# A depthwise-convolution stage on one Trainium2 core: other row counts for its bands and its transfers

## The chip, the cores and the metric

The kernel runs on one core of one Trainium2 chip. The time is device microseconds for one whole execution. The median of three runs of the kernel before is 13,051.52 us (13,051.22 to 13,052.03).

## The reference, cut to what matters

The input x has 4 images of 64 channels of 512 x 512 float32. Two residual layers, each on a group-normalised input, are computed. The second one splits the channels: the last 48 go through a 1x1 convolution, a 3x3 depthwise convolution, products of spectra of 8x8 patches and a channel norm; the first 16 (the *local branch*) go through two depthwise convolutions whose taps depend on the image:

```python
LOCAL = 16
def dynamic_local(x, w1, b1, w2, b2, k):
    pooled = x.mean((2, 3))
    h = relu(pooled @ w1.T + b1)
    kern = (h @ w2.T + b2).reshape(B, C, k, k)
    return depthwise_conv(x, kern, 'SAME')      # each image has its own taps
x1, x2 = x[:, :LOCAL], x[:, LOCAL:]
x1 = dynamic_local(x1, ..., 3)
x1 = dynamic_local(x1, ..., 5)
x2 = fsas(x2, ...)
return conv1x1(concatenate([x1, x2], axis=1), last_w, last_b)
```

## The kernel before, in words

The program has three stages, one after the other, with all engines joined between them. The first takes statistics of x and prepares constants. The second is the local branch: it computes the 16 local channels of every image, 64 *cells* (image, channel) in all, and stores them in a scratch tensor in HBM. The third and longest handles the other 48 channels row block by row block, reads the scratch tensor (`mixed`), and writes the output. The change touches the second stage alone.

**The tiling of the local branch.** One image channel is 512 rows of 512 values. Rows lie on partitions. `bands(H)` (line 127) cuts the 512 rows into NB = 5 bands and gives three row ranges for each: the rows stored (r0 to r1), the rows of the 3x3 result that the 5x5 needs (two more on each side, y0 to y1) and the rows of x that are loaded (one more on each side again, z0 to z1). `program` reads them as `BANDS`. So a band takes one load of z1 - z0 rows of 2 KB (line 672), and one store of r1 - r0 rows of 2 KB (line 663).

**The steps.** Two cells make a pair, so a pair has NSTEP = 10 steps, and the loop runs over 32 pairs: 320 steps. Step n of the pair handles band n % 5. In it:

- SP loads `xl[:, n % 2]` (line 672) once `z_low` of step n - 2 has released that half of the buffer (the wait on `l_z` ahead of it), then waits for the result of step n - 4 and stores it to scratch (line 663, LAG = 4). The SP queue holds loads and stores alternately and in this order.
- ScalarE, `z_high`: waits for the load, scales `xl` in place (line 698), and casts it to f16 (line 703); then `y1_high` of step n - 1 (line 709), an f16 copy of the 3x3 result.
- TensorE, `three`: 9 matmuls of 512 columns for the 3x3 (3 column taps, 3 products of high and low f16 parts each), then `five` of step n - 1: 15 matmuls for the 5x5. All go through the helper `split`, line 646. The stationary operand is a band matrix `T` that holds the taps.
- VectorE: `z_low` of step n (line 801), `y1_low` of step n - 1 (line 807), up to ten operations that build the next cell's `T_sum` (lines 781 and 783) or the split of it into `T_hi` and `T_lo` (lines 793 and 795), and `y2_out` of step n - 2 (line 816), which first waits until the store of two steps earlier has left `y2[:, n % 2]`.

`xl`, `z`, `y1` and `y2` each have two halves. The two transfers are:

```python
sp.dma_start(xl[0:z1 - z0, n % 2, :],
             x_rows[bass.ds(b * C + c2 * 2 + n // NB, 1), z0:z1, :]
             .rearrange("a r w -> (a r) w")).then_inc(l_in[n % 2], 16)
lagging(store_local, k, n, LAG, first)
...
sp.dma_start(y2_rows[bass.ds(k * 2 + n // NB, 1), r0:r1, :].rearrange("a r w -> (a r) w"),
             y2[0:r1 - r0, n % 2, :]).then_inc(l_st[n % 2], 16)
```

In the trace `y` stands for `y1` or `y2`: on lines 646, 807 and 709 it is `y1`, on lines 816 and 663 it is `y2`. After the last store has landed (the wait at the end of the SP block) the third stage begins, with a memset of `raw` on GpSimd (line 987).

Of the kernel before, what the change touches and what calls it, by code (L numbers as in the profile page):

```python
# [126 lines left out]
def bands(H):  # L127

    out = []
    n = -(-H // LB_ROWS)  # L130
    for i in range(n):
        r0, r1 = i * H // n, (i + 1) * H // n
        y0, y1 = max(0, r0 - 2), min(H, r1 + 2)
        z0, z1 = max(0, y0 - 1), min(H, y1 + 1)
        out.append(((r0, r1), (y0, y1), (z0, z1)))
    return out


def program(nc, t):
# [22 lines left out]
    HWID = W // 2  # L162
    RPG = PS // NFIN
    BANDS = bands(H)
    NB = len(BANDS)
    assert W == 512 and NPAIR % 8 == 0 and NST % 2 == 0 and NS1 == 16 and NBK == 3
# [1279 lines left out]
```

## Time and profile before

| | |
|---|---|
| median of three runs | 13,051.52 us |
| the profiled execution, its own time | 13,064.68 us |
| its span, first to last instruction | 13,062.8 us |
| first stage | 0 to 953 us |
| local branch, first load to the next stage's first memset | 953 to 3,544 us |
| third stage | from 3,544 us to the end |
| mean granted TensorE clock | 0.953 |

Times are us from the span's start. PE is TensorE's matmuls, PEld its weight loads, DVE is VectorE, ACT ScalarE, POOL GpSimd, SPq the queue of SyncE that issues DMAs. In a timeline a row has the start, the duration, the engine, the line and the operation, and in brackets how long the engine sat idle before it and what released it. In a table of groups, "busy us, mean ns" is followed by the idle time just before the group's instructions. The granted clock is 1.00 at 2.4 GHz and 0.50 at 1.2 GHz.

### The profile page before, as it was taken

The numbers are of one execution on the slowest core, as the hardware profiler recorded it, in microseconds if no ns is written. First come the engines' busy times: TensorE is split into PE (matmuls) and PEld (weight loads), VectorE is DVE, ScalarE is ACT, GpSimd is POOL, SyncE is SP. The second block draws the span as 40 slices with busy tenths as digits, with TensorE's granted clock in tenths as the row PEclk, the third lists the DMA queues.
The fourth block names the chain that finished last, engine by engine and source line by source line (L and its number), as shares of the span: only waits on it lengthen the run. The fifth ranks groups of instructions, "written<-read, shape, count | busy, mean of one in ns | idle before, by whom it ended". The sixth has DMA issues, their size and how long they took to land.

```text
span 13062.8 us, 447980 instructions
## 1 busy us (share of the span) xinstructions
PE 10027.7 (77%) x177420; PEld 7017.5 (54%) x177420; DVE 9675.9 (74%) x16014; ACT 6776.4 (52%) x11762; POOL 5515.0 (42%) x4371
## 2 busy tenths in 40 slices
PE   2107777777588888887888888788888878888888
PEld 2104444434366666665666666566666656666665
DVE  7875555555478888886888888688888867888887
ACT  1002222222266666665666666566666656666665
POOL 0000000000155666654555556465656645555665
PEclk9998888888799999998999999899999989999999
DMA  7851111111155555544555555455555545555554
GB/s 298 319 218 54 54 53 53 54 53 53 47 86 92 92 92 94 94 87 83 92 92 94 93 92 92 73 92 92 92 92 94 93 80 88 91 96 94 92 92 87
DMA packets 1552065, 1267.58 MB, mean 97 GB/s; under 512 B 41437, under 2 KB 1467864, under 8 KB 1535448
## 3 DMA queue, kind: packets, MB, share of 16 engines
q1 hardware_dynamic: 1551748, 1264.51, 45.8%
q8 instruction: 100, 1.64, 0.1%
q10 hardware_dynamic: 200, 1.29, 0.0%
q14 instruction: 17, 0.14, 0.0%
HBM read 930.10 MB, written 335.54 MB: 97 GB/s over the span
## 4 chain that ended last, share of the span: by engine, by line
PE 33%; DVE 18%; issue 10%; ACT 5%; POOL 3%; DMA 2%; SPq 1%; DVEq 1%; ACTq 0%; POOLq 0%
PE banks L1152 18%; DVE hidden_lo L1369 5%; PE banks L1187 5%; PE banks L1212 4%; PE banks L1144 4%; ACT hidden_hi L1274 4%; DVE ot L1364 3%; DVE prod L1376 3%; DVE var L1347 2%; DVE u_sum L1338 2%; DVE d L1342 2%; POOL band L1006 2%; DMA xa<-in_x_dram 2%; ACT kspec L1280 1%; PE banks L1201 1%
## 5 line engine op out<-in xcount | busy, mean ns | idle before, releaser
L1152 PE MATMUL banks<-hidden_lo,G_hi 101*128 101x64 f16 x36864 | 3551.8, 195 | 592.7 <-DVE hidden_lo L1369 352.6
L1152 PEld LDWEIGHTS banks<-hidden_lo,G_hi 101*128 101x128 f16 x36864 | 3356.8, 103 | 1070.4 <-DVE hidden_lo L1369 559.6
L1152 PE MATMUL banks<-hidden_hi,G_lo 101*128 101x64 f16 x36864 | 3537.6, 195 | 14.9 <-issue 14.9
L1152 PE MATMUL banks<-hidden_hi,G_hi 101*128 101x64 f16 x36864 | 3536.2, 195 | 0.0
L1152 PEld LDWEIGHTS banks<-hidden_hi,G_hi 101*128 101x128 f16 x36864 | 3363.9, 103 | 163.9 <-issue 163.9
L1152 PEld LDWEIGHTS banks<-hidden_hi,G_lo 101*128 101x128 f16 x36864 | 3363.4, 103 | 2.5 <-issue 2.5
L1369 DVE SCALAR_TENSOR_TENSOR hidden_lo<-banks,hidden_hi 100x576 f16<-100x576 f32 x4096 | 3020.3, 753 | 391.6 <-ACT hidden_hi L1274 380.2
L1274 ACT ACTIVATE hidden_hi<-banks 100x576 f16<-100x576 f32 x4096 | 2577.5, 649 | 775.5 <-PE banks L1144 770.8
L1006 POOL TENSOR_SCALAR band<-raw,in_a_cur 113x258 f32<-113x258 f32 x2560 | 2347.1, 940 | 241.5 <-DMA raw<-in_x_dram 123.7
L1144 PE MATMUL banks<-hid_cur_hi,wins_lo 49*128 49x144 f16 x16384 | 1726.7, 229 | 641.3 <-DVE d L1342 278.0
L1030 POOL TENSOR_SCALAR xa<-xa,a_cur,c_cur 128x2048 f32<-128x2048 f32 x256 | 525.1, 2051 | 3551.4 <-DMA xa<-in_x_dram 3551.4
L1376 DVE TENSOR_TENSOR prod<-banks,kspec 128x256 f32<-128x256 f32 x3072 | 1153.5, 417 | 1083.0 <-ACT kspec L1280 1081.6
L1144 PEld LDWEIGHTS banks<-hid_cur_hi,wins_lo 49*128 49x128 f16 x16384 | 803.6, 94 | 1843.9 <-issue 754.3
L1144 PE MATMUL banks<-hid_cur_lo,wins_hi 49*128 49x144 f16 x16384 | 1694.9, 225 | 0.0
L1144 PE MATMUL banks<-hid_cur_hi,wins_hi 49*128 49x144 f16 x16384 | 1694.8, 226 | 0.0
L1280 ACT COPY kspec<-banks 128x512 f32<-128x512 f32 x1536 | 900.8, 586 | 1465.7 <-PE banks L1152 1456.8
L987 POOL MEMSET raw<- 113x2580 f32 x1 | 2.3, 2253 | 3541.6 <-POOLq L650 3541.6
L1287 ACT ACTIVATE vpix<-banks 64x512 f32<-64x512 f32 x1536 | 907.6, 591 | 946.1 <-PE banks L1152 937.3
L1212 PE MATMUL banks<-mixed,final_w 128*128 128x512 f32 x2048 | 1161.0, 651 | 94.1 <-DVE ot L1364 55.4
L1334 DVE TENSOR_TENSOR wins_lo<-band,wins_hi 113x800 f16<-113x800 f32 x1024 | 944.1, 985 | 100.9 <-ACT wins_hi L1270 100.9
L698 ACT ACTIVATE xl<-xl,taps 108x512 f32<-108x512 f32 (+3 forms) x320 | 260.2, 813 | 1453.4 <-DMA xl<-in_x_dram 1444.2
L1270 ACT CAST wins_hi<-band 113x800 f16<-113x800 f32 x1024 | 903.1, 883 | 169.3 <-POOL band L1006 169.3
(202 smaller groups left out, 17889.4 us busy)
## 6 DMA issues: line engine op xcount, KB each, us to landing
xs<-in_x_dram SPq DMA_DIRECT2D x128, 2048.0 KB, 7.4
xa<-in_x_dram SPq DMA_DIRECT2D x512, 512.0 KB, 9.2
out_dram<-ot SPq DMA_DIRECT2D x512, 512.0 KB, 6.1
raw<-in_x_dram SPq DMA_DIRECT2D x496, 481.9 KB, 7.2
mixed<-local_scratch SPq DMA_DIRECT2D x512, 128.0 KB, 8.5
local_scratch<-y SPq DMA_DIRECT2D x192, 204.0 KB
xl<-in_x_dram SPq DMA_DIRECT2D x128, 216.0 KB
local_scratch<-y SPq DMA_DIRECT2D x128, 206.0 KB
```

What stands on the lines that cost most here:

```text
L1006: last = nc.gpsimd.tensor_scalar(band[:, r, :], raw[:, r, :], in_a_cur[:, :], None, ALU.mult)
L1144: last = nc.tensor.matmul(banks[:, s1_slot(m) + s, h * 256:h * 256 + 3 * NF], wins[g][rows, h * (HP // 2) + m, :], hid_cur[w][rows, :], st ...
L1152: last = nc.tensor.matmul(to, G[g][:, ch, columns], hidden[h][:, o, :], start=n == 0, stop=n == 2)
L1187: last = nc.tensor.matmul(banks[PX * s:PX * (s + 1), BU + n, :], K["inverse"][:, :], prod[:, s, :, :].rearrange("p i c -> p (i c)")[:, n * ...
L1212: nc.tensor.matmul(banks[:, BF[f], :], final_w[:, :, :].rearrange("p s c -> p (s c)"), mixed[:, f * RPG:(f + 1) * RPG, :].rearrange("p r x ...
L1270: nc.scalar.copy(window_at(0, i), window_of(i)).then_inc(wins_hi, 1)
L1274: nc.scalar.activation(hidden_at(0, m), hidden_from(m), ACT.Copy, scale=1 / HID_SCALE).then_inc(s1_act, 1)
L1280: nc.scalar.copy(kspec[:, q % 2, :, :], banks[:, q % 2 * 2 + 1, :].rearrange("p (c o) -> p o c", o=PW)).then_inc(qk_act, 1)
L1287: last = nc.scalar.activation(by_patch(vpix[PX * s:PX * (s + 1), :, r * VB:(r + 1) * VB]), from_bank(banks[0:PX, r % 2 * 2:r % 2 * 2 + 2, ...
L1334: v.tensor_tensor(window_at(1, i), window_of(i), window_at(0, i), ALU.subtract).then_inc(wins_lo, 1)
L1369: v.scalar_tensor_tensor(hidden_at(1, m), hidden_from(m), 1 / HID_SCALE, hidden_at(0, m), ALU.mult, ALU.subtract).then_inc(s1_dve, 1)
L1376: last = v.tensor_tensor(by_patch(prod[:, s, :, q * QKB:(q + 1) * QKB]), from_bank(banks[:, q % 2 * 2, :], s), from_copy(kspec[:, q % 2, : ...
```

## The change

Only `bands` is changed. It gives another list of row ranges for H = 512; everything else reads them from it.

```diff
     n = -(-H // LB_ROWS)
-    for i in range(n):
-        r0, r1 = i * H // n, (i + 1) * H // n
+    mid = H // n // 16 * 16
+    ends = [(H - (n - 2) * mid) // 2 + i * mid for i in range(n - 1)]
+    for r0, r1 in zip([0] + ends, ends + [H]):
         y0, y1 = max(0, r0 - 2), min(H, r1 + 2)
         z0, z1 = max(0, y0 - 1), min(H, y1 + 1)
-        out.append(((r0, r1), (y0, y1), (z0, z1)))
+        rows = -(-(z1 - z0) // 16) * 16
+        z0 = min(z0, H - rows)
+        out.append(((r0, r1), (y0, y1), (z0, z0 + rows)))
     return out
```

| band | 0 | 1 | 2 | 3 | 4 | sum |
|---|---|---|---|---|---|---|
| rows loaded, before | 105 | 108 | 109 | 108 | 106 | 536 |
| rows loaded, after | 128 | 112 | 112 | 112 | 128 | 592 |
| rows of the 3x3 result, before | 104 | 106 | 107 | 106 | 105 | 528 |
| rows of the 3x3 result, after | 114 | 100 | 100 | 100 | 114 | 528 |
| rows stored, before | 102 | 102 | 103 | 102 | 103 | 512 |
| rows stored, after | 112 | 96 | 96 | 96 | 112 | 512 |

The number of bands, steps, matmuls and transfers stays as it is.

## Rows read from the trace of the kernel before

**Rows 1.** The page: mean busy tenths of the 16 DMA engines, 40 equal slices.

```profile
DMA  7851111111155555544555555455555545555554
```

**Rows 2.** A stretch inside the branch: busy us (instructions), clock, DMA share, GB/s.

```profile
core 0: us, PE busy (x) PEld busy (x) DVE busy (x) ACT busy (x) POOL busy (x), PEclk, DMA share, GB/s
1200.00:3400.00 2200.00, 1602.76 (x6575) 887.93 (x6574) 1118.58 (x2846) 543.56 (x822) 0.00 (x0) 0.85 0.17 54
```

**Rows 3.** Waits in the local branch: us in total, times, longest.

```profile
ACT xl L698 <- DMA xl<-in_x_dram: 1444.2, 140, 18.0
PE banks L646 <- DVE z_lo L801: 705.4, 128, 18.6
DVE y L816 <- DMA local_scratch<-y: 206.9, 99, 7.7
```

**Rows 4.** The tile xl: all runs of `z_low`, durations in ns, first and last start.

```profile
L801 DVE TENSOR_TENSOR z_lo<-xl,z_hi x320: 682/689/698, 966.3 to 3517.3; 108x512 f16<-108x512 f32 x64, 105x512 f16<-105x512 f32 x32, 109x512 f16<-109x512 f32 x32, 106x512 f16<-106x512 f32 x32
```

**Rows 5.** Groups by shape, 1200 to 3400 us: scaling of xl, first 3x3 matmuls.

```profile
L698 ACT ACTIVATE xl<-xl,taps 109x512 f32<-109x512 f32 x55 | 44.7, 813 | 815.5 <-DMA xl<-in_x_dram 815.5
L646 PE MATMUL banks<-z_lo,T_hi 109*107 109x512 f16 x165 | 106.6, 646 | 510.2 <-DVE z_lo L801 510.2
L646 PE MATMUL banks<-z_lo,T_hi 106*105 106x512 f16 x165 | 73.3, 445 | 87.1 <-DVE z_lo L801 87.1
```

**Rows 6.** SP's queue and ScalarE in order of time: one slow load.

```profile
2037.51 0.25 SPq L663 DMA_DIRECT2D local_scratch<-y  x1
2038.12 0.97 SPq L672 DMA_DIRECT2D xl<-in_x_dram  x1
2042.91 5.78 SPq L663 DMA_DIRECT2D local_scratch<-y  x1
2057.58 0.81 ACT L698 ACTIVATE xl<-xl,taps 109x512 f32<-109x512 f32 x1 [13.69 <-DMA xl<-in_x_dram]
```

**Rows 7.** Stretches with few transfers under way (columns as in rows 2).

```profile
3534.00:3541.00 7.00, 0.00 (x0) 0.00 (x0) 0.00 (x0) 0.00 (x0) 0.00 (x0) 0.50 0.06 22
...
953.00:956.00 3.00, 0.00 (x0) 0.00 (x0) 2.91 (x13) 0.00 (x0) 0.00 (x0) 1.00 0.42 145
```

**Rows 8.** The branch's first load, and ScalarE's `z_high` behind it.

```profile
952.97 27.84 SPq L672 DMA_DIRECT2D xl<-in_x_dram  x5
956.06 0.82 ACT L698 ACTIVATE xl<-xl,taps 105x512 f32<-105x512 f32 x1 [18.04 <-DMA xl<-in_x_dram]
956.91 0.62 ACT L703 CAST z_hi<-xl 105x512 f16<-105x512 f32 x1
```

**Rows 9.** TensorE: the branch's 1st and 13th matmul, and an unbroken stretch of 46.

```profile
967.26 0.64 PE L646 MATMUL banks<-z_lo,T_hi 105*104 105x512 f16 x1 [18.56 <-DVE z_lo L801]
...
972.39 0.58 PE L646 MATMUL banks<-z_lo,T_hi 108*106 108x512 f16 x1
...
1999.79 0.38 PE L646 MATMUL banks<-z_hi,T_lo 105*104 105x512 f16 x1
...
2009.52 0.38 PE L646 MATMUL banks<-y_hi,T_lo 104*102 104x512 f16 x1
```

**Rows 10.** VectorE in a step with ten operations on T_sum; ScalarE's `y1_high` after it.

```profile
2019.48 0.68 DVE L807 SCALAR_TENSOR_TENSOR y_lo<-banks,y_hi 106x512 f16<-106x512 f32 x1
2020.08 2.87 DVE L783 SCALAR_TENSOR_TENSOR T_sum<-diagonals,taps,T_sum 128x132 f32<-128x132 f32 x10
...
2023.47 0.69 DVE L801 TENSOR_TENSOR z_lo<-xl,z_hi 108x512 f16<-108x512 f32 x1
...
2023.74 0.60 ACT L709 ACTIVATE y_hi<-banks 107x512 f16<-107x512 f32 x1 [2.84 <-PE banks L646]
```

**Rows 11.** The end of the branch: the last result, the next stage's first memset.

```profile
3531.94 0.69 DVE L816 TENSOR_SCALAR y<-banks 103x512 f32<-103x512 f32 x1 [7.73 <-DMA local_scratch<-y]
3543.76 2.25 POOL L987 MEMSET raw<- 113x2580 f32 x1 [3541.59 <-POOLq L650]
```

**Rows 12.** The page's DMA issues: KB each, median us from issue to landing.

```profile
xa<-in_x_dram SPq DMA_DIRECT2D x512, 512.0 KB, 9.2
```

## The prediction, made before the changed kernel was run

> **What bounds the kernel now.** I read the page's slices first. Slices 1 to 3 are the first stage and 12 to 40 the third; 4 to 11 are the local branch, and there the 16 DMA engines are busy a tenth to a fifth on average [rows 1]. In a stretch inside the branch TensorE is busy 1603 of 2200 us, VectorE 1119, ScalarE 544, and only 54 GB/s move at a DMA share of 0.17, with a granted clock of 0.85 [rows 2]. So no engine is full and the DMA engines look idle. Yet the waits say that ScalarE stood 1444 us for the loads of `xl`, and TensorE 705 us for what ScalarE and VectorE make of them; VectorE also stood 207 us until a store had left `y2` [rows 3].
>
> Grouped by shape, the stall has an address. There are 55 of each band in 2200 us, so a cell of five steps takes about 40 us; the 320 `z_low` start in 3517.3 - 966.3 = 2551 us, 39.98 us for every five [rows 4]. ScalarE stood 815.5 / 55 = 14.8 us before each 109-row band, TensorE 510.2 / 55 = 9.3 us before it and 1.6 us before each 106-row one, and not at all before those of 105 and 108, which have no such row [rows 5]. A load of nearly the same size is slow or fast by its row count. The queue's rows show how slow: a store of 103 rows goes out at 2037.51, the load of 109 rows behind it at 2038.12, and ScalarE starts on it at 2057.58 [rows 6]: 212 rows of 2 KB in 20.1 us, 0.095 us per row. At the branch's end nothing but the last 103-row store is under way: 22 GB/s at a DMA share of 0.06, one sixteenth [rows 7]. That is one DMA engine, at 2048 B / 22 GB/s = 0.093 us per row. Against that, while the branch's first loads (105, then 108 rows) run, the share is 0.42 at 145 GB/s [rows 7], and 105 rows issued at 952.97 are in use at 956.06, 3.1 us later [rows 8].
>
> 105 rows use 15 engines, 108 use 12, 109 and 103 (both prime) 1, 106 use 2 and 102 use 6, if the number is the largest divisor up to 16. Then the one engine that every transfer uses gets per cell 7 + 9 + 109 + 9 + 53 = 187 rows of loads and 17 + 17 + 103 + 17 + 103 = 257 of stores, 444 rows x 0.093 = 41 us, against a cell of 40. This engine bounds the stage. A mean over 16 hides it. Two further marks: the store after the slow load holds SP's queue for 5.78 us instead of 0.25 [rows 6], and the matmuls after the long stall have a mean duration of 646 ns where unstalled ones have 380 [rows 5, 9].
>
> The Trainium skill ("DMA: Bandwidth & Descriptors", the section on why a DMA increments its semaphore by 16) says that a transfer takes the largest number of engines up to 16 that divides the slowest dimension of both sides. By that rule the three new counts, which no row here shows, get 16 each; with the rows alone that is the reading above carried on. The trace agrees for 103 rows, with its 0.06.
>
> **The change, part by part.** *Transfers.* 128, 112 and 96 are multiples of 16. On 16 engines each gets (592 + 512) / 16 = 69 rows per cell, 6.4 us where it was 41. No row shows 112, 96 or 128 rows of 2 KB; the nearest, 105 rows on 15 engines, has 7 rows per engine and 3.1 us [rows 8]. The new ones have 6 to 8, so I take 3.1 us (0.1 more for 128 rows). The far end is 9.2 us, the median landing of the 512 KB loads of `xa` [rows 12]; the near end is 3.0. The 10% more bytes loaded cost nothing: DMA engines fall to about a quarter busy. *Matmuls.* Their number (24 a step) and width (512 columns) stay; the rows of operand and result change. Pitch is the same for 105*104 and 104*102: 45 intervals in 9.73 us, 0.2162 us [rows 9]. Row counts from 96 to 128 I cost at nothing; the weight loads, of at most 114 columns, run beside 512 columns. *ScalarE and VectorE* work along 512 or 132 values whatever the row count: `z_low` takes 682 to 698 ns over all four counts of rows [rows 4].
>
> **What is late next: TensorE.** 24 x 0.2162 = 5.19 us a step, 25.9 a cell. VectorE needs 1119 / 55 = 20.4 us a cell and ScalarE 9.9 [rows 2]. The order of VectorE's work could still hold it. With t the start of a step on TensorE, `three` is done at t + 8 x 0.216 + 0.38 = t + 2.1 [rows 9], `y1_low` can start at t + 2.75 after ScalarE's 0.60 [rows 10], and it, the ten T_sum operations and `y2_out` take 2023.47 - 2019.48 = 3.99 us, then `z_low` 0.69 [rows 10]: done at t + 7.4. VectorE's next `y1_low` can't start before t + 5.19 + 2.75 = 7.94. So it waits 0.5 us in such a step for TensorE, and this `z_low` is for the step that starts at t + 10.4. *Loads.* A load goes out at `z_low` of two steps earlier. Load, ScalarE's 1.47 [rows 8], `z_low` 0.69 and about 0.5 for issue and hand-over make one round in two steps, 10.38 us: a landing up to 7.7 us fits, 3.1 does with 4.6 to spare. *Stores.* `y2_out` must find its half free two steps later; with 3.1 us it does. SP's queue holds 2 issues of about 0.3 us a step.
>
> **The sum.** TensorE's first matmul starts at 967.26 as now, since it waits for the first T matrices. The first 13 run at 1.2 GHz, 0.43 us apart [rows 9]: 2.7 us more. Then 7680 x 0.2162 = 1660.4 us. TensorE ends at 2630.6 with its last 0.2, the last `y2_out` a microsecond later at 2631.6, the store lands by 2634.7. Today `y2_out` starts at 3531.94 and the next stage's memset at 3543.76 [rows 11]; of these 11.8 us the write of 103 rows on one engine takes 103 x 0.093 = 9.6, the operation 0.7, and 1.5 are issue and the start of the next stage. Now that memset starts at about 2636. The gain is 3543.8 - 2636 = 908 us. By parts, per cell of 40.0: TensorE's waits 510.2 / 55 + 87.1 / 55 = 10.9 us [rows 5]; what 40.0 - 25.9 - 10.9 leaves, 3.2 us, is matmuls at the lower clock, 15 at 0.21 more each; 14.1 x 64 = 902, and 5 to 6 at the end. The third stage reads the same scratch bytes and stays. The profiled execution took 13,064.7 us, so 12,157 by its own account; the median of the runs is 13.2 us lower, which gives 12,144. I say **12,145**. A measurement of this kernel can tell about 0.2% from no change, 26 us; the gain is 7%.
>
> **The rivals.**
>
> *The round of the loads binds.* If a load lands after 9.2 us as `xa` does [rows 12], a round is 11.84 us for two steps, 0.73 a step more than TensorE, 320 x 0.73 = 234 us: 12,379. From 7.7 us on it decides. For it: no row of these shapes. Against: the 3.1 us of the branch's first load [rows 8], and that `xa`'s figure belongs to twice the bytes with three other transfers queued beside it.
>
> *VectorE binds in part.* If hand-overs between engines cost 1.0 us more in a long step than the rows have, the three longest steps of a cell are each late by 0.5: 64 x 1.5 = 96 us, 12,241. For it: 79% busy, with slack of 0.5 in a long step. Against: two light steps follow, and TensorE runs 46 matmuls unbroken across steps [rows 9].
>
> *The new counts are split worse (slower).* If 112 and 96 rows went to one engine as 109 do, that engine had 1104 - 256 (the 128-row loads) + 16 = 864 rows a cell, 80.4 us: 64 x 40.4 = 2586 us more, 15,640. It decides from 430 rows a cell on the fullest engine, today's load. Between, say two engines for each, it is 440 rows and no change: the change would not do what it says. For it: no row has these counts. Against: today's six counts all fit the divisor reading.
>
> *TensorE is faster than its pitch.* The cell would then be VectorE's 20.4 us, 1306 us in all, 355 less: 11,790. The Trainium skill ("TensorE: Matmul & The Clock Gate", section "Back-to-back issue gap") gives about 131 ns a matmul as the sustained rate at 512 columns. By that rule this case would come about; the trace disagrees, with 0.2162 us over 45 intervals without a gap [rows 9].
>
> **How the numbers follow.** My forecast, TensorE-bound with small losses, 0.82; loads' round in part 0.07; VectorE in part 0.07; faster TensorE 0.01; split worse 0.02; no change 0.01. The range: 12,130 if landings and ends go better, since 7680 pitches are a floor; up to 12,245, which takes in VectorE's case and the part of the loads' case up to about 8.3 us of landing. The first, second and third cases are all faster: 0.97, same 0.01, slower 0.02.
>
> **What the profile after would show.** The local branch's stretch has clock 1.00, TensorE busy over 95%, and goes from 953 to about 2636 us. ScalarE's wait for `xl` is gone but for the first load; VectorE no longer waits for stores; ScalarE waits for TensorE in every step. All `z_low` start 5.19 us apart in the mean. No DMA issue of line 663 lasts over 1 us. Wrong would be: waits of TensorE on `z_low` in most steps (loads' round if ScalarE waits for DMA, VectorE if not), a pitch other than 0.216, or a third stage that is longer or shorter by over 20 us.

## The result

The changed kernel takes 12,146.97 us in the median of four runs (12,139.01 to 12,155.47), the kernel before 13,051.78 (13,051.22 to 13,052.72, four runs). The ratio is 0.9307, with a 95% interval of 0.9291 to 0.9323: 905 us or 6.9% less. The prediction was 12,145, with a range of 12,130 to 12,245.

The line numbers of the changed kernel are 3 higher from `bands` on: line 646 is now 649, 672 is 675, 663 is 666, 698 is 701, 801 is 804, 816 is 819, 987 is 990. First the page's slices of the changed kernel, TensorE, its clock and the DMA engines; a slice is now 303 us.

```profile
PE   1108999988888888788888887888888878888887
PEclk9999999989999999899999998999999989999999
DMA  7872333234555555455555554555555445555554
```

The local branch has shrunk from eight slices to about five and a half (4 to 9), and in them TensorE's digit is 8 or 9 while the DMA digit reads 2 or 3. The stage moves more in a microsecond now: the same transfers, with 10% more loaded, in less time. A stretch inside the branch, with the columns of [rows 2]:

```profile
1100.00:2600.00 1500.00, 1500.00 (x6936) 873.71 (x6935) 1188.52 (x3003) 554.98 (x868) 0.00 (x0) 1.00 0.30 87
```

TensorE is busy 1500 of 1500 us at a granted clock of 1.00, where it was 1603 of 2200 at 0.85 [rows 2]. The waits in the whole branch, from 953 to 2640 us, answer to [rows 3]:

```profile
ACT y_hi L712 <- PE banks L649: 1043.2, 319, 12.8
DVE y_lo L810 <- ACT y_hi L712: 285.5, 318, 1.9
DVE y L819 <- PE banks L649: 45.3, 65, 2.6
...
PE banks L649 <- DVE z_lo L804: 18.6, 1, 18.6
ACT xl L701 <- DMA xl<-in_x_dram: 18.2, 2, 17.7
```

ScalarE's 1444 us for loads have become 18, at the very start; TensorE's 705 are 18.6, once, before its first matmul. ScalarE and VectorE now wait for TensorE, and `y2_out` no longer waits for a store. The tile `xl` (the answer to [rows 4]) has all 320 `z_low` in 2619.5 - 967.8 = 1651.7 us, 25.89 a cell of five steps, and for the loads a time from issue to landing:

```profile
L804 DVE TENSOR_TENSOR z_lo<-xl,z_hi x320: 676/682/691, 967.8 to 2619.5; 112x512 f16<-112x512 f32 x96, 128x512 f16<-128x512 f32 x64
...
DMA to landing us min/median/max: 2.5/2.8/4.4
```

The ends, in order of time (compare [rows 9, 11]): TensorE's first matmul and its last, the last `y2_out`, the next stage's first memset.

```profile
968.78 0.65 PE L649 MATMUL banks<-z_lo,T_hi 128*114 128x512 f16 x1 [18.55 <-DVE z_lo L804]
...
2631.99 0.38 PE L649 MATMUL banks<-y_hi,T_lo 114*112 114x512 f16 x1
...
2632.41 0.69 DVE L819 TENSOR_SCALAR y<-banks 112x512 f32<-112x512 f32 x1 [2.56 <-PE banks L649]
...
2635.91 2.25 POOL L990 MEMSET raw<- 113x2580 f32 x1 [2633.74 <-POOLq L653]
```

The memset was at 3543.76 and is at 2635.91: 907.9 us gone from the branch. From there to the end the profiled executions need 13,062.8 - 3543.8 = 9519.0 us before and 12,137.1 - 2635.9 = 9501.2 after, 18 less, although that code is the same. The profiled execution after is also the fastest of its four. In the medians the whole is 905, so the branch accounts for the change; what the third stage took in the unprofiled executions is not on record.

### The profile page after: what moved, and what is told of

Read it like the earlier page. It is cut to its first block, busy times and chain, and to the rows that moved or that the text cites. A ratio compares the mean times of both kernels' runs of the same rounds, so it can differ in the third digit from the quotient of the medians.

```text
span 12137.1 us, 447980 instructions
## 1 busy us (share of the span) xinstructions
PE 9809.0 (81%) x177420; PEld 6941.3 (57%) x177420; DVE 9689.1 (80%) x16014; ACT 6755.8 (56%) x11762; POOL 5508.5 (45%) x4371
## 4 chain that ended last, share of the span: by engine, by line
PE 37%; DVE 21%; issue 11%; ACT 6%; POOL 1%; DMA 1%; DVEq 1%; SPq 1%; ACTq 0%; POOLq 0%
PE banks L1155 20%; DVE hidden_lo L1372 6%; PE banks L1190 6%; PE banks L1215 5%; PE banks L1147 5%; ACT hidden_hi L1277 4%; DVE ot L1367 4%; DVE prod L1379 3%; DVE var L1350 2%; DVE u_sum L1341 2%; DVE d L1345 2%; ACT kspec L1283 1%; DVE y L1357 1%; PE banks L1204 1%; DVEq L913 1%
## 5 line engine op out<-in xcount | busy, mean ns | idle before, releaser
L1028 POOL TENSOR_TENSOR d<-d,ln_b 128x768 f32<-128x768 f32 x512 | 944.8, 1845 | 91.4 <-POOL d L1025 91.4
```

Source lines behind the costliest of these rows:

```text
L1028: nc.gpsimd.tensor_tensor(chunk, chunk, across(ln_b), ALU.add).then_inc(b_pool, 1)
```

## The experiments

All kernels but e7 and e8 differ from one of the two only in the rows of each band, written out as two lists in `bands` (here called STORED and LOADED; where a list of loads leaves a band to the rows that it needs, those rows are printed). The cut of code shows the lines added to the kernel before:

```diff
+    r0 = 0
+    for stored, loaded in zip(STORED, LOADED):
+        r1 = r0 + stored
         y0, y1 = max(0, r0 - 2), min(H, r1 + 2)
         z0, z1 = max(0, y0 - 1), min(H, y1 + 1)
+        loaded = loaded or z1 - z0
+        z0 = min(z0, H - loaded)
+        out.append(((r0, r1), (y0, y1), (z0, z0 + loaded)))
+        r0 = r1
```

The count *rows on the fullest engine* is worked out from the lists, each transfer's rows divided by their largest divisor up to 16, and summed over the ten transfers of a cell. The cell is the time between the first and the last `z_low` of each trace, divided by 319 and times five. Ratios are to runs of the kernel before on the same chip, whose medians lay between 13,048.8 and 13,065.6 us; each interval is within 0.0017 of its ratio but for the last but one (0.0010). Differences in us are of medians from different chips, on which the kernel before differs by up to 17 us; where a step is small the ratio decides.

| run | stored | loaded | rows on the fullest engine | cell, us | median, us | ratio |
|---|---|---|---|---|---|---|
| before | 102 102 103 102 103 | 105 108 109 108 106 | 444 | 39.98 | 13,051.8 | 1 |
| after | 112 96 96 96 112 | 128 112 112 112 128 | 69 | 25.89 | 12,147.0 | 0.9307 |
| e3 | 102 102 104 102 102 | 105 108 110 108 105 | 118 | 25.88 | 12,148.0 | 0.9301 |
| e2 | as after | 115 102 102 102 115 | 129 | 25.90 | 12,146.2 | 0.9304 |
| e5 | as after | 128 118 118 118 128 | 225 | 25.89 | 12,142.2 | 0.9305 |
| e4 | as after | 128 112 113 112 128 | 175 | 26.46 | 12,187.1 | 0.9334 |
| e9 | as e3 | 105 108 113 108 106 | 267 | 27.30 | 12,245.8 | 0.9377 |
| e1 | as before | 112 112 112 112 112 | 292 | 28.43 | 12,318.4 | 0.9428 |
| e10 | as before | 105 108 109 108 108 | 400 | 36.43 | 12,838.9 | 0.9830 |
| e6 | as after | 128 113 113 113 128 | 387 | 37.21 | 12,874.2 | 0.9857 |
| e7 | before, 16 matmuls a step | | 444 | 39.94 | 13,030.6 | 0.9984 |
| e8 | after, 16 matmuls a step | | 69 | 20.12 | 11,760.5 | 0.9014 |

**Is it multiples of 16, or only the bad divisors?** e3 moves a single stored row from the last band to the middle one, so that 103, 109 and 106 are gone:

```diff
-STORED (102, 102, 103, 102, 103)   LOADED (105, 108, 109, 108, 106)
+STORED (102, 102, 104, 102, 102)   LOADED (105, 108, 110, 108, 105)
```

> Bands of 102, 102, 104, 102, 102 stored rows, loads exactly as needed: 105, 108, 110, 108, 105. Only the two primes and 106 are gone; no count is a multiple of 16. Theory (number of engines is the largest divisor up to 16: 15, 12, 11, 12, 15 for loads, 6, 6, 13, 6, 6 for stores; fullest engine 118 rows a cell, 11 us; longest landing, a 102-row store on 6 engines, about 4 us): TensorE-bound as the changed kernel, 12,147 us within 20. Rival (it takes multiples of 16, all 16 engines, to get the gain): clearly above 12,200.

Measured: 12,148.0 us, the time of the changed kernel, with not one count a multiple of 16. In its stretch from 1200 to 2500 us TensorE is busy 1300 of 1300. e2 keeps the stored rows of the change and loads only what is needed:

```diff
-LOADED (128, 112, 112, 112, 128)
+LOADED (115, 102, 102, 102, 115)
```

> Stored rows of the changed kernel (112, 96, 96, 96, 112), but each load only of the rows needed: 115, 102, 102, 102, 115 (5 and 6 engines by the divisor). Fullest engine 23 + 17 x 3 + 23 + 32 = 129 rows a cell, 12 us; landing 4.3 us. Theory: 12,147 us within 20, the padding of the loads is worth nothing here. Rival (loads need 16 engines): above 12,200.

Measured: 12,146.2. Padding the loads bought nothing; five or six engines per load, the number by the divisor, are enough here. e5 goes to two engines for three of five loads:

```diff
-LOADED (128, 112, 112, 112, 128)
+LOADED (128, 118, 118, 118, 128)
```

> The changed kernel with the three middle loads of 118 rows (2 x 59, so two engines). Fullest engine 3 x 59 + 16 + 32 = 225 rows a cell, 20.9 us; landing 59 x 0.093 + 2.2 = 7.7 us, just the 7.7 us from which the prediction's round of the loads decides. Theory: no measurable loss, 12,147 us, at most 12,200. Rival (any load on few engines stalls): three lateness of 2 us a cell, 12,500.

Measured: 12,142.2, no loss. A load of 118 rows is issued at 2001.90 and ScalarE starts on it at 2009.95, 8.05 us later, after a wait of 1.89 us. TensorE feels none of it: in this trace too it is busy 1300 us of the 1300 from 1200 to 2500. The two ends of that load:

```profile
2001.90 0.25 SPq L675 DMA_DIRECT2D xl<-in_x_dram  x1
```

```profile
2009.95 0.81 ACT L701 ACTIVATE xl<-xl,taps 118x512 f32<-118x512 f32 x1 [1.89 <-DMA xl<-in_x_dram]
```

**What does one transfer on one engine cost?** e4 gives the middle load one row more:

```diff
-LOADED (128, 112, 112, 112, 128)
+LOADED (128, 112, 113, 112, 128)
```

> The changed kernel with the middle band's load of 113 rows in place of 112 (a prime, so one engine). Fullest engine: 69 - 7 + 113 = 175 rows a cell, 16.3 us, far below TensorE's 25.9. Theory (a single late landing stalls, whatever the mean load): it lands after 113 x 0.093 + 2.2 = 12.7 us, 12.7 us ahead of its step it was issued, and 2.4 us of ScalarE and VectorE follow: TensorE 2.4 us late per cell, 64 x 2.4 = 157, 12,300 us (12,250 to 12,400). Rival (only throughput of the fullest engine counts): 12,147.

Measured: 12,187.1, 40 us over the changed kernel where 157 was expected. It is a loss by its ratio (0.9334, 0.9319 to 0.9350, against 0.9307, some 35 us), with intervals that overlap; the cell in the trace says it more clearly, 26.46 us against 25.89. The long load does take long: issued at 2025.34, in use at 2037.27, 11.93 us.

```profile
2025.34 0.24 SPq L675 DMA_DIRECT2D xl<-in_x_dram  x1
```

```profile
2037.27 0.81 ACT L701 ACTIVATE xl<-xl,taps 113x512 f32<-113x512 f32 x1 [5.77 <-DMA xl<-in_x_dram]
```

With 2.8 us for a load of 7 to 8 rows per engine, the other 105.5 rows took 9.1 us: 0.086 us per row of 2 KB. For the long pair of [rows 6] the same reckoning gives (20.1 - 2.8) / 204.5 = 0.085. The prediction's 0.093 had part of the fixed time in it: the stretch that it was read from, 3534 to 3541, begins in one in which only 12 GB/s move (first line below), as the store starts. Where the kernel before keeps one engine at work for longer, 25 GB/s move (second line), about 0.08 us a row (columns of [rows 2]):

```profile
3533.00:3536.00 3.00, 0.00 (x0) 0.00 (x0) 0.00 (x0) 0.00 (x0) 0.00 (x0) 0.50 0.06 12
...
2044.00:2049.00 5.00, 5.00 (x25) 2.94 (x24) 3.72 (x12) 0.00 (x0) 0.00 (x0) 1.00 0.07 25
```

The expected 12.7 us was 0.8 too much. Of the 2.4 us of expected lateness another 1.1 goes because the load is issued 13.8 us before TensorE is due to use it (at 2039.14, one pitch after its matmul at 2038.92) and not 12.7; TensorE starts at 2039.52, 0.4 us late.

**Do slow loads or slow stores make the loss?** e1 cures the loads and leaves the two stores of 103 rows:

```diff
-LOADED (105, 108, 109, 108, 106)
+LOADED (112, 112, 112, 112, 112)
```

> Bands of before (102, 102, 103, 102, 103 rows stored), but every load has 112 rows. Theory (one DMA engine carries the whole of each 103-row store, and the next load waits behind it in that engine's queue): two of five loads per cell land after about 9.6 + 0.7 + 2.2 = 12.5 us in place of 2.8, each makes TensorE 2 to 5 us late: 12,430 us, between 12,330 and 12,720; ScalarE still waits for xl, twice per cell. Rival A (only the work of the fullest engine counts, 35 + 257 = 292 rows a cell x 0.093 = 27.2 us against TensorE's 25.9): about 12,230. Rival B (the slow loads are the whole story, stores don't matter): 12,147, the time of the changed kernel.

Measured: 12,318.4, 171 us over the changed kernel: below the theory's range, above both rivals. Its waits from 1200 to 2500 us (45.7 cells):

```profile
ACT xl L701 <- DMA xl<-in_x_dram: 603.8, 92, 7.1
DVE y L819 <- DMA local_scratch<-y: 243.4, 91, 3.0
...
PE banks L649 <- DVE z_lo L804: 98.4, 91, 1.5
```

Twice a cell a load of 112 rows makes ScalarE wait 6.6 us. It goes out behind a long store: the store goes out at 2013.54, the load at 2014.15, and ScalarE starts on it at 2024.75. The same load lands in 2.8 us in the changed kernel, so the reading that fits is a queue on the one engine that both use. The place is the theory's; the size is not, as TensorE stands 1.1 us each time (1.3 by the cell, half of 28.43 - 25.89) and not 2 to 5. e9 is the other half, the loads slow, no store long:

```diff
-STORED (112, 96, 96, 96, 112)      LOADED (128, 112, 112, 112, 128)
+STORED (102, 102, 104, 102, 102)   LOADED (105, 108, 113, 108, 106)
```

> Stores of 102, 102, 104, 102, 102 rows (6, 6, 13, 6, 6 engines), loads of 105, 108, 113, 108, 106: one load on one engine and one on two, as in the kernel before, but no long store in front of them. Fullest engine 267 rows a cell. Theory (a slow load alone is nearly hidden by its lead, 11.9 us landing cost 0.6 us a cell with one prime load; it is the long store in front of it on the same engine that makes it late): 12,180 to 12,260 us. Rival (the slow loads are most of the 905 us): above 12,600.

Measured: 12,245.8, 99 us over the changed kernel and inside the theory's range; the rival is out. The slow stores alone cost 171 us, the slow loads alone 99 (158 and 91 by the ratios), and both in one kernel 905. The losses don't add. By the rows on the fullest engine that is what to expect: at 0.085 us a row it needs 24.8 us a cell in e1 and 22.7 in e9, both below TensorE's 25.9, and 37.7 in the kernel before. The first two lose only by lateness, the third has more work on that engine than a cell has time. (The two halves are not exact: e1 loads 112 rows everywhere, and e9's long load has 113 rows for 109.)

**Does the fullest engine set the cell of the kernel before?** e7 takes a third of the work from TensorE there: the product of the values' high part with the low part of T is left out of both convolutions, and the output is that much less exact.

```diff
-for i, (g, h) in enumerate(((0, 1), (0, 0), (1, 0))):
+for i, (g, h) in enumerate(((0, 1), (0, 0))):
...
-        start=dx == 0 and i == 0, stop=dx == side - 1 and i == 2)
+        start=dx == 0 and i == 0, stop=dx == side - 1 and i == 1)
```

> The kernel before without the third product (high part of the values with the low part of T) in the local branch: 16 matmuls a step in place of 24, 8.6 us of matmuls less in a cell; the output is less exact. Theory (one DMA engine sets the cell of 40 us): no change, 13,050 us within 60. Rival (the cell is TensorE's work plus waits, and shrinks with it): 64 x 8.6 = 553 less, 12,500, or more with the lower clock.

Measured: ratio 0.9984 (0.9974 to 0.9993), some 20 us and not 553, and a cell of 39.94 us for 39.98. TensorE's work, its waits and its lower clock were all inside the time of something else. e10 instead takes 44 rows from the fullest engine:

```diff
-LOADED (105, 108, 109, 108, 106)
+LOADED (105, 108, 109, 108, 108)
```

> The kernel before with one number changed: the last band loads 108 rows in place of 106 (12 engines in place of 2). Fullest engine 400 rows a cell in place of 444. Theory now (cell = rows on the fullest engine x 0.085 us plus 2 to 3 us in which that engine has nothing, as its queue runs dry while a load waits for its buffer): 36 to 37 us a cell, 12,800 to 12,870. Rival A (the cell is one long stall at 109 rows and TensorE's waits at 106, 1.6 us, are all that goes): 12,950. Rival B (rows on the fullest engine only, 0.090 each): 36.0 us, 12,800.

Measured: 12,838.9, cell 36.43, both as the theory had them. The cell lost 3.55 us for 44 rows, 0.081 a row. Rival A's 12,950 is out. Rival B's cell of 36.0 is close, and its time of 12,800 lies just below the lowest of four runs (12,826.8) and below the 12,808 to 12,851 that the ratio's interval gives, so this run alone hardly tells it from the theory. e6 fills the same engine with loads alone:

```diff
-LOADED (128, 112, 112, 112, 128)
+LOADED (128, 113, 113, 113, 128)
```

> The changed kernel with the three middle loads of 113 rows each, so three of five loads on one engine. Theory (the fullest engine sets the cell as in the kernel before, where 444 rows made 40.0 us): 339 + 16 + 32 = 387 rows a cell, 34.9 us by the 0.090 us per row of before, 36 by 0.093: 64 x (9.0 to 10.1) = 575 to 645 us over the changed kernel, 12,720 to 12,800. Rival (each slow load adds its own lateness of 2.4 to 5 us): 12,610 to 13,110, with an engine that is idle part of the time.

Measured: 12,874.2, 727 us over the changed kernel and above the theory's 12,800, inside the rival's wide range. The theory as it was put here, rows times a price, missed; the rival's engine that is idle part of the time is what the trace shows. With 387 rows the cell, 37.21 us, is longer than e10's with 400. ScalarE's starts show why:

```profile
2012.69 0.81 ACT L701 ACTIVATE xl<-xl,taps 113x512 f32<-113x512 f32 x1 [7.34 <-DMA xl<-in_x_dram]
2022.60 0.81 ACT L701 ACTIVATE xl<-xl,taps 113x512 f32<-113x512 f32 x1 [7.94 <-DMA xl<-in_x_dram]
2032.54 0.81 ACT L701 ACTIVATE xl<-xl,taps 113x512 f32<-113x512 f32 x1 [7.99 <-DMA xl<-in_x_dram]
2034.40 0.80 ACT L701 ACTIVATE xl<-xl,taps 128x512 f32<-128x512 f32 x1
2039.09 0.80 ACT L701 ACTIVATE xl<-xl,taps 128x512 f32<-128x512 f32 x1
2050.02 0.81 ACT L701 ACTIVATE xl<-xl,taps 113x512 f32<-113x512 f32 x1 [5.63 <-DMA xl<-in_x_dram]
```

While the three loads follow one another, one lands every 9.9 us, and the engine has no time to spare: a load's 113 rows and a store's 6 make 119 x 0.085 = 10.1 us. The next long one goes out only at 2038.14, 5.6 us after the last was used, when the buffer is free. So the cell is the rows on the fullest engine at 0.085 us plus the time in which it has nothing: 4.3 us in e6 (37.2 - 32.9), 2.4 in e10, 2.2 in the kernel before (40.0 - 37.7). That division is worked out from row counts and not read from a track of the engine. But the idle time itself can be seen, in both kernels, as stretches in which no DMA engine is busy. The first line is of e6, the second of the kernel before, with the columns of [rows 2]:

```profile
2034.00:2035.00 1.00, 0.21 (x1) 0.21 (x2) 0.96 (x2) 1.00 (x3) 0.00 (x0) 0.85 0.00 0
```

```profile
2037.00:2038.00 1.00, 1.00 (x4) 0.49 (x3) 0.89 (x2) 0.00 (x0) 0.00 (x0) 0.63 0.00 0
```

In the kernel before, 12 GB/s follow from 2038 to 2041 at a DMA share of 0.06, half the usual rate of one engine: part of what the division calls idle is the start of a transfer.

**What is next after the change?** e8 leaves out the same product in the changed kernel.

> The changed kernel with the same product left out: TensorE needs 17.3 us a cell. Theory (TensorE sets the cell of 25.9 us; VectorE, 20.4 us, is next): 64 x 5.0 = 320 less than the changed kernel, 11,825 us (11,790 to 11,900), TensorE waiting for VectorE. Rival (something else holds the cell near 25.9): 12,147.

Measured: 11,760.5, 386 us under the changed kernel, more than the 320 expected and outside the range of 11,790 to 11,900, as the cell fell by 5.8 us and not by 5.0. Its stretch from 1200 to 2200 us:

```profile
1200.00:2200.00 1000.00, 890.23 (x3976) 486.70 (x3974) 989.45 (x2582) 504.32 (x747) 0.00 (x0) 1.00 0.39 112
```

VectorE is busy 989 of 1000 us, and the cell is 20.12: TensorE set the 25.89, and VectorE is next, as the theory had it. The full kernel's VectorE shows 1188.52 / 1500 x 25.89 = 20.5 us a cell, more than this whole cell: operations issued back to back overlap a little (a `y1_low` of 0.68 us is followed after 0.60 [rows 10]), so busy time measured with gaps overstates a little what the engine needs when it is full. The 16-matmul kernel isn't offered as a faster version, since it computes less; none of the others beats the changed kernel beyond its noise.

## Why the prediction was right

- *One DMA engine bounds the branch, through the row counts.* Right. Fewer matmuls leave the kernel before at 0.9984 (e7), fewer rows on that engine make it faster (e10), and one stored row moved to another band gives the whole gain (e3). The number of engines as largest divisor up to 16 is in accord with all the row lists tried; that is the rule of the Trainium skill ("DMA: Bandwidth & Descriptors", on why a DMA increments its semaphore by 16), and the traces agree: 11.93 us from issue to use for 113 rows (e4), 2.8 to landing for 112.
- *Its size.* Off in one term. The step 444 rows x 0.093 = 41 us against a cell of 40 read as an engine that is always full. The row takes 0.085 us, 37.7 us in all, and in about 2 us of each cell that engine rests or only starts. No step of the sum to 12,145 uses the 41 us.
- *The last store.* Too slow by another term: the sum adds 1.5 us for issue and the next stage's start to 3.1 us that already run from issue to use. It comes to 5.1 us from the start of `y2_out` to the next memset; measured 2635.91 - 2632.41 = 3.5.
- *Nearest rows for the new transfers.* 3.1 us taken, 2.8 measured in the median, 4.4 at most. The far end of 9.2 played no part.
- *TensorE is late next, at 0.2162 us a matmul.* Measured (2631.99 - 968.78 - 2.0) / 7679 = 0.2163, with 2.0 us more for the first ten, which begin at the lower clock (0.43 us apart), where 2.7 were expected. TensorE did start 1.5 us later than before, at 968.78; the first stage ended that much later, which nothing in the change explains. These errors cancel, which is luck: memset at 2636 expected, 2635.91 measured. So is part of the 2 us between 12,145 and 12,147: the prediction had the profiled execution at 12,157, it took 12,139, and its four runs spread over 16 us.
- *VectorE has half a microsecond in a long step.* `y1_low` waits 0.64, 0.84 and 0.51 us for ScalarE behind steps with nine or ten operations, over 1.1 behind the light ones, and TensorE waits for `z_low` only once, at the start:

```profile
2008.70 0.69 DVE L810 SCALAR_TENSOR_TENSOR y_lo<-banks,y_hi 114x512 f16<-114x512 f32 x1 [0.64 <-ACT y_hi L712]
...
2019.09 0.69 DVE L810 SCALAR_TENSOR_TENSOR y_lo<-banks,y_hi 100x512 f16<-100x512 f32 x1 [0.51 <-ACT y_hi L712]
```

- *The rivals.* The loads' round does not bind in the changed kernel. In e5 three loads of a cell, used up to 8.05 us after their issue, 0.35 beyond the 7.7 from which that rival was to decide, cost nothing, and in e4 11.93 us once a cell cost 0.6: the bound is for late loads one after the other, while a few use up the lead. The rival of counts that are split worse was not met by the counts of the change, and its slow end by none that was tried; e6, with three of five loads on one engine, gives back 727 of 905 us. A faster TensorE: the pitch stayed 0.216 us through the whole branch, but for its first matmuls. The section "Back-to-back issue gap" of "TensorE: Matmul & The Clock Gate" in the Trainium skill has about 131 ns; the measurement decides against it.
- *The third stage stays.* In the medians it did. In the single profiled executions it took between 9488.7 (e8) and 9519.0 us (before) with the same code throughout, and the runs after differ by up to 16 us where those of before on that chip differ by 1.5. Why is open; no run was made on it.

## What to carry to other kernels

The row counts of the transfers decided here over how many DMA engines each is spread: before looking at bytes, look at the divisors, and sum for each stage the rows on the engine that every transfer uses. A mean DMA share of 0.17 can hide one engine at about 0.94 (37.7 of 40.0 us, worked out from row counts). If one such count is bad, a lead of two steps may hide it; test two together before calling either harmless, as 99 and 171 us became 905. A multiple of 16 is a safe choice but not the point: 5 to 15 engines (e2, e3) gave the same time once TensorE was the bound.

## What was not expected of the hardware

A load of 112 rows, 16 engines by the divisor, comes late behind a long store on one engine: in e1 a 112-row load that lands after 2.8 us in the changed kernel is in use only 10.6 us after its issue. And SP's queue is held at times: issuing a store took 4.06 to 4.90 us in e6, while two loads of 113 rows were under way, and 5.78 in the kernel before [rows 6], against 0.34 now. The prediction had read the 5.78 as a mark of the full engine. That a backlog on that engine holds the queue fits all three, but no run was made on it.
